# A three-layer graph convolution on one core: places for rows beside the ring in the first layer, and dense node ranges by layer five, eleven and eleven

### What is the reference?

```python
def _rgcn_conv(x, edge_index, edge_type, W, root, bias):
    src, dst = (edge_index[0], edge_index[1])
    x_src = x[src]
    out = x @ root + bias
    for r in range(N_REL):
        mask = (edge_type == r).astype(x.dtype)
        s = jax.ops.segment_sum(x_src * mask[:, None], dst, num_segments=N_NODES)
        c = jax.ops.segment_sum(mask, dst, num_segments=N_NODES)
        mean = s / jnp.maximum(c, 1.0)[:, None]
        out = out + mean @ W[r]
    return out
```

### What does the change do?

- `WINDOWS` goes from (5, 9, 9) to (5, 11, 11). Two more windows, of four groups each, are dense in layers two and three; layer two builds six windows instead of four. The ranks of windows 9 and 10 form a fourth phase ahead of the main loop.
- In the first layer 16 more groups have a place: twelve in xn and four in yst. FIRST = R + SPARE = 25 groups are gathered ahead of POOL's branch. `landed`, `rows_at`, `place_of` and `before_of` say where a group's rows lie, on which semaphore they land, and which group has to be consumed first.
- ACT waits for the sums of these 25 groups ahead of its first matrix (afull lies over xn) and ahead of the first E item of the main loop (yst).
- `schedule` knows the 25 places in layer one, and sets the first C item of that layer behind the sums of 25 groups.

```diff
-WINDOWS = (5, 9, 9)
+WINDOWS = (5, 11, 11)
...
         def step_pool():
             nonlocal pool
             n = len(arrive)
-            if n >= NS or (n >= R and n - R >= len(eaten)):
+            if n >= NS:
                 return False
-            pool = max(pool, eaten[n - R] if n >= R else 0.0) + ntile[n] * gather
+            before = n - R
+            if li == 0:
+                before = -1 if n < first else n - first if n < first + R else n - R
+            if before >= len(eaten):
+                return False
+            pool = max(pool, eaten[before] if before >= 0 else 0.0) + ntile[n] * gather
...
-            elif nx and (free or nx[0] != "G") and (n == NS or (nx[0] == "X" and not li) or due <= pe):
+            elif nx and (free or nx[0] != "G") and (nx[0] != "C" or li or n >= min(first, NS)) and (n == NS or (nx[0] == "X" and not li) or due <= pe):
...
-    layers = schedule(pl, R)
+    SPARE = NB * P // 512 + YS
+    FIRST = R + SPARE
+    layers = schedule(pl, R, FIRST)
...
+        s_spare = [sem(f"s_spare{i}") for i in range(SPARE)]
...
+        place_of = lambda n: n if n < R else (n - FIRST) % R
+        spare_of = lambda n: n - R if R <= n < FIRST else None
+        before_of = lambda n: n - FIRST if n < FIRST + R else n - R
+        NXN = SPARE - YS
...
-        AHEAD = min(R, sbase[1])
+        AHEAD = min(FIRST, sbase[1])
+
+        def landed(n):
+            return s_ring[place_of(n)] if spare_of(n) is None else s_spare[spare_of(n)]
+
+        def rows_at(n, i, m):
+
+            s = spare_of(n)
+            if s is None:
+                at = place_of(n) * 512 + i * P
+                return ring[0:m, at:at + P]
+            if s < NXN:
+                return xn[0:m, 4 * s + i, :]
+            return yst[0:m, s - NXN, i * P:(i + 1) * P]
 
         def gather(e, n):
             li, g = sgroups[n]
-            if n >= R:
-                e.wait_ge(q["s_pe"], n - R + 1)
+            if n >= FIRST:
+                e.wait_ge(q["s_pe"], before_of(n) + 1)
...
+            if n == NB:
+                e.wait_ge(q["s_pe"], FIRST)
...
                         if n == 0:
+
                             e.wait_ge(q["s_vio"], 1)
+                            e.wait_ge(q["s_pe"], FIRST)
```

More of the change, by code:

```diff
@@ L106, in constants, with schedule @@
     }
-def schedule(pl, R):
+def schedule(pl, R, first):
     land = 2.5
@@ L712, in rgcn_kernel @@
         for n, (_, g) in enumerate(sgroups):
-            ring_total[n % R] += 16 * len(tiles[g])
-            ring_need[n] = ring_total[n % R]
-        AHEAD = min(R, sbase[1])
+            if spare_of(n) is None:
+                ring_total[place_of(n)] += 16 * len(tiles[g])
+                ring_need[n] = ring_total[place_of(n)]
+            else:
+                ring_need[n] = 16 * len(tiles[g])
+        AHEAD = min(FIRST, sbase[1])
[9 more added lines that the diff above has]
+            return yst[0:m, s - NXN, i * P:(i + 1) * P]
         def gather(e, n):
             li, g = sgroups[n]
-            if n >= R:
-                e.wait_ge(q["s_pe"], n - R + 1)
+            if n >= FIRST:
+                e.wait_ge(q["s_pe"], before_of(n) + 1)
             for i, t in enumerate(tiles[g]):
                 m = rows_of[t]
-                at = (n % R) * 512 + i * P
-                e.indirect_dma_start(ring[0:m, at:at + P], None, Y[li % 2],
+                e.indirect_dma_start(rows_at(n, i, m), None, Y[li % 2],
                                      bass.IndirectOffsetOnAxis(ap=idxc[0:m, t:t + 1], axis=0)
-                                     ).then_inc(s_ring[n % R], 16)
+                                     ).then_inc(landed(n), 16)
         def gpsimd_engine(e):
@@ L883, in pe_fast @@
                         o = sum_cols(e, li, it)
-                        e.wait_ge(s_ring[n % R], ring_need[n])
+                        e.wait_ge(landed(n), ring_need[n])
                         for i, t in enumerate(tiles[g]):
                             m = rows_of[t]
-                            at = (n % R) * 512 + i * P
-                            last = e.matmul(o, ring[0:m, at:at + P], S[0:m, n % NS, i, :],
+                            last = e.matmul(o, rows_at(n, i, m), S[0:m, n % NS, i, :],
                                             start=(i == 0), stop=(i == len(tiles[g]) - 1))
@@ L1664, in general @@
                 for n in range(AHEAD):
-                    e.wait_ge(s_ring[n], ring_need[n])
+                    e.wait_ge(landed(n), ring_need[n])
                 e.wait_ge(q["s_yev"], NB)
```

### Where does the old version spend its time?

The page is one execution under the profiler, slowest core; times in us unless marked ns, Lnnn a source line. Parts: engine busy times, 40 slices in busy tenths (PEclk is TensorE's granted clock), DMA queues, the critical chain, the costliest instruction groups (busy, mean ns, idle before and its releaser), DMA issues.

```text
span 2212.4 us, 27610 instructions
## 1 busy us (share of the span) xinstructions
PE 1596.0 (72%) x7831; PEld 1141.3 (52%) x7831; DVE 1241.2 (56%) x4096; ACT 1003.9 (45%) x1499; POOL 1552.5 (70%) x1506
## 2 busy tenths in 40 slices
PE   6602767879898885558999887886567777877643
PEld 3301434545565554347777555554356666666532
DVE  4887988989986663223248776553133232433343
ACT  4400002446676781146667676682244454544200
POOL 0182888777777777747777777777377777777774
PEclk9855667989999996679999999998688898889855
DMA  6310222334444453267774444454465565666431
GB/s 203 139 30 18 58 67 69 109 106 134 131 161 149 152 174 112 81 206 224 218 223 152 147 151 144 152 169 147 127 204 169 169 188 169 197 188 189 118 87 49
DMA packets 164847, 314.28 MB, mean 142 GB/s; under 512 B 34816, under 2 KB 85120, under 8 KB 164692
## 3 DMA queue, kind: packets, MB, share of 16 engines
q1 hardware_dynamic: 113096, 210.74, 28.1%
q0 software_dynamic: 47936, 98.12, 17.0%
q10 hardware_dynamic: 3660, 3.60, 0.6%
HBM read 206.52 MB, written 105.80 MB: 141 GB/s over the span
## 4 chain that ended last, share of the span: by engine, by line
POOL 53%; issue 18%; PE 11%; DVE 9%; DMA 5%; ACT 1%; ACTq 1%; DVEq 0%; SPq 0%; POOLq 0%
POOL ring L724 53%; DMA aring<-a_dram 3%; PE psD L970 2%; PE psY L764 2%; DMA ring<-ytab,idxc 1%; PE psRB L888 1%; PE psB L970 1%; DVE rows L1197 1%; ACT afull L1046 1%; DVE S L1347 1%; PE psGR L888 1%; DVE V L1382 1%; DVE V L1398 1%; PE psT L764 1%; ACTq L1016 1%
## 5 line engine op out<-in xcount | busy, mean ns | idle before, releaser
L724 POOL DMA_INDIRECT ring<-ytab,idxc x1498 | 1549.5, 1034 | 638.7 <-issue 450.0
L970 PE MATMUL psD<-afull,xs 128*128 128x512 f32 (+1 forms) x1666 | 573.9, 472 | 57.9 <-ACT afull L1046 29.3
L1347 DVE TENSOR_SCALAR S<-iota,relc,wc 128x128 f32<-128x128 f32 x1498 | 420.7, 365 | 114.5 <-PE psGR L888 73.2
L1046 ACT ACTIVATE afull<-aring 128x1024 fp32r<-128x1024 f16 (+1 forms) x350 | 345.9, 1032 | 209.5 <-DMA aring<-a_dram 140.0
L970 PEld LDWEIGHTS psD<-afull,xs 128*128 128x128 f32 (+1 forms) x1666 | 332.6, 207 | 128.6 <-issue 31.9
L888 PE MATMUL psRB<-S,ring 128*128 128x128 f32 x1516 | 250.5, 317 | 171.4 <-DMA ring<-ytab,idxc 168.5
L888 PE MATMUL psGR<-S,ring 128*128 128x128 f32 x1480 | 241.1, 316 | 175.1 <-DMA ring<-ytab,idxc 163.1
L888 PEld LDWEIGHTS psRB<-S,ring 128*128 128x128 f32 x1516 | 225.9, 224 | 209.1 <-issue 158.7
L888 PEld LDWEIGHTS psGR<-S,ring 128*128 128x128 f32 x1480 | 219.9, 224 | 209.1 <-issue 162.9
L1074 ACT ACTIVATE aring<-afull 128x1024 f16<-128x1024 f32 (+1 forms) x225 | 234.1, 1040 | 21.0 <-ACT afull L1070 0.7
L1070 ACT ACTIVATE afull<-psT 128x512 fp32r<-128x512 f32 x295 | 171.6, 593 | 103.8 <-PE psT L986 101.5
(11 more groups left out here) (197 smaller groups left out, 1470.0 us busy)
## 6 DMA issues: line engine op xcount, KB each, us to landing
aring<-a_dram SPq DMA_DIRECT2D x168, 512.0 KB
a_dram<-aring SPq DMA_DIRECT2D x108, 512.0 KB
ytab<-yst SPq DMA_DIRECT2D x144, 256.0 KB
ring<-ytab,idxc POOLq DMA_INDIRECT x1498
hrows<-yst SPq DMA_DIRECT2D x96, 64.0 KB
xst<-hrows SPq DMA_DIRECT2D x24, 256.0 KB
xst<-in_x SPq DMA_DIRECT2D x12, 256.0 KB
yst<-in_x SPq DMA_DIRECT2D x11, 256.0 KB, 4.2
```

The source lines that it names most:

```text
L724: e.indirect_dma_start(ring[0:m, at:at + P], None, Y[li % 2], bass.IndirectOffsetOnAxis(ap=idxc[0:m, t:t + 1], axis=0)).then_inc(s_ring[n ...
L970: last = e.matmul(bank[:], xs[0:m, s, i, :], a, start=(i == 0 and s == 0), stop=(i == NB - 1 and s == 1))
L1046: e.activation(afull[:, n % AF, 0:m, :], aring[:, cc % AS, o:o + m, :], ACT.Copy).then_inc(q["s_cv"], 1)
L1347: last = e.tensor_scalar(S[:, n % NS, i, :], iota[:], relc[:, t:t + 1], wc[:, t:t + 1], ALU.is_equal, ALU.mult)
```

### How long did it take before?

| | us |
|---|---|
| median of 3 runs | 2215.41 (2212.78 to 2215.83) |
| the profiled execution | 2214.16 |
| its span, first to last instruction | 2212.4 |
| mean granted clock of PE, share of full speed | 0.841 |

### What happened to the run time?

The edit saved 2.3% of the run time.

The changed kernel takes 2163.29 us (median of 9 runs) against 2213.69 for the kernel before (10 runs): a ratio of 0.977, 95% interval 0.976 to 0.978, or 50 us less. 2183 was forecast. One of the nine took 2294.32 us at a granted clock of 0.681, against 0.873 to 0.880 in the others, and the ratio leaves it out. The profiled execution has a span of 2157.1 us, 55.3 under that of the kernel before.

| stretch, us | before | after | difference | forecast |
|---|---|---|---|---|
| to the first gather | 99.3 | 101.4 | +2.0 | 0 |
| layer one, to the restart | 860.6 | 841.1 | -19.5 | -17 |
| layer two, to the restart | 635.6 | 641.2 | +5.6 | +22 |
| layer three, to the last gather | 596.3 | 555.3 | -40.9 | -36 |
| behind it | 20.6 | 18.1 | -2.5 | 0 |

What follows compares the result with a forecast made beforehand. POOL was taken as today's bound, with PE taking over in layer two. Layer one -17, layer two +22 and layer three -36 sum to -31, from the median of 2215.4 (profiled execution 2214.2) to 2183 us; range 2130 to 2250.

Steps and rivals of the forecast that it cites:

- The hole of layer one: POOL's 40.3 us wait in layer one is filled, less 15.6 locked by VectorE and 7.3 for new ranks: gain 17 us.
- The fourth phase: Ahead of layer one's main loop, ranks of windows 9 and 10 cost POOL 7.3 us; their delay, some 17, is covered.
- PE takes over: In layer two PE, not POOL, sets the built windows: 658 us against 635.6, a loss of 22.
- 207 to the fifth close: Layer two's start to its fifth window close, bound by loads: 207 us instead of 211, with eight sums fewer.
- 413 for the six windows: Layer two's six built windows take 68.8 us each, 413 in all, without ring waits and with fewer sums.
- 38 for the end: After layer two's last close: today's 26.6 us plus 12 for ten late blocks, 38 us.
- Layer three: POOL still bounds it: 442 gathers at 1.258, 556 us against 596, less 4 for waiting gathers: gain 36.
- loads that starve the ring: Rival: layer three's windows at 48 us leave ten groups behind, 603 us instead of 556; 2226 in all, chance 0.09.
- The slower one: Rival: layer two's built windows keep today's mean of 81.0 us, a loss of 95; 2256 in all, chance 0.20.
- POOL as the only bound of layer two: Rival: POOL stays layer two's bound, 442 x 1.285 + 26.6 = 594.6, a gain of 41; 2120 in all, chance 0.12.
- the run ahead gains nothing: Rival: late matrices refill the ring in layer one, POOL waits later for what it saved; 2200 in all, chance 0.10.
- A group's sums: In layer two each group's sums take PE 4 x 0.165 = 0.66 us, used to shorten the loaded and built windows.

Runs made afterwards that it cites:

- the places alone: Changed kernel with WINDOWS put back to (5, 9, 9), only the 16 new places kept: 2190.59 us, 0.988 of the kernel before.
- with ten: Changed kernel with WINDOWS (5, 10, 10), one dense window less in layers two and three: 2157.08 us, 0.973 of the kernel before.
- the three alone: Changed kernel with layer two's low product, half its conversions or every fourth gather left out, one per run: 2161.07, 2155.60 and 2148.24 us.
- all together: Changed kernel with low product, half the conversions and every fourth gather of layer two left out at once: 2120.61 us, 0.956 of the kernel before.

### Why the prediction came out as it did

- **The hole of layer one.** -17 forecast, -19.5 measured, and -25.1 where no fourth phase follows. The gathers of 10.21 and 5.06 us stand beside the third phase's scan and multiplication as argued, and the fourth phase's locks are the gathers of 3.21 and 4.11 us. The whole-instruction lock that the Trainium skill describes ("SBUF — State Buffer", section "Who interferes with whom") fits these numbers too: 10.21 us beside a scan of 10.37. The mechanism held. The fourth phase was forecast to cost 7.3 us by its locks and to be covered otherwise, and it costs 5.6 (841.1 against 835.5) where it takes 17.7 uncovered; this held too. That the size came within 3 us is in part luck: POOL's gathers took 24.6 us less than before (815.5 against 840.1), and the restart behind them 25.6 us instead of 20.5, where the forecast had no change. With the places alone the two are 29.0 less and 3.9 more. No run shows why the restart is longer.
- **Layer two: "PE takes over".** This is the step that failed. Its terms were 207 to the fifth close (204.3 measured), 413 for the six windows (404.8) and 38 for the end (32.1), each a little too large, so +22 became +5.6. But the reason given was wrong: taking PE's work away gave nothing, nor did ScalarE's, nor both. POOL stayed a bound beside them. It was expected to wait for psGR and psRB all through, and it waited 15.6 us over the whole kernel, most of it in the loaded windows and none in the built ones beyond its ordinary step. That the sum still came within 17 us is in part luck: PE, ScalarE and POOL happen to need times for a built window that lie close together, and the ring covers most of the difference. What the profile before did show and I passed over: PE waited 38.5 us for gathers in three of the four windows, and I took that off as if POOL would then be ahead for good. The order hands out 14 groups with each window, and 14 groups are some 74 us of POOL at the 1.33 us measured there.
- **The end of layer two.** The late blocks and the last window behind POOL's last gather were foreseen, but only as a term of 38 us. They are what the eleventh window costs: 57 us from last gather to restart, against 24 with ten.
- **Layer three.** -36 forecast, -40.9 measured, 1.256 us a gather as before. The 4 us set aside for loads that starve the ring were not needed; that rival does not hold, at 37 to 42 us a window behind the second close.
- **Rivals.** The slower one wanted 81 us a built window, and they took 67.5. POOL as the only bound of layer two (594.6) did not come either: its gathers took 584.3 us where 442 x 1.285 is 568, and the next layer started 57 us behind the last one and not 26.6, as the dense part outlasted it. That the run ahead gains nothing is refuted by the places alone, which took 25.1 us off layer one.

One term of layer two was mis-sized apart from that. A group's sums were put at 4 x 0.165 = 0.66 us, but the trace of the kernel before has two products to a tile, 1516 in the earlier trace rows and 1480 more for psGR, on 1498 tiles:

```profile
L888 PE MATMUL psGR<-S,ring 128*128 128x128 f32 x1480 | 241.1, 316 | 175.1 <-DMA ring<-ytab,idxc 163.1
```

These are 491.6 us for 374.5 groups, or 1.31 us a group. The new list has 30 sums ahead of the fifth close, five fewer than before, and a mean of 13.5 in a built window. With 1.31 us the same working gives 204 and 400 us instead of 207 and 413, against 204.3 and 404.8 measured.

Of the 24 us between the forecast difference (-31) and that of the profiled executions (-55), 16 lie in layer two and 5 in layer three.

### What carries over to other kernels?

When several engines follow one written order, a busy share of over 90% on one of them does not make it the bound: relieve it alone, and see whether the time falls. Nor does a relief that saves nothing clear the engine: here the three alone gave -3, 1 and 5 us of 405, and all together 36. A buffer between a producer and a consumer of nearly equal rates hides which of them is slower for as long as it is neither full nor empty, so work out how many items the order asks for in each stage and what they take at the producer's rate in that stage. Work that is moved off the slowest engine should go where others have room: here the eleventh window, built in the second layer, cost about what it saved, and built in the third it saved 11 us.

### What was not expected of the hardware?

In layer three a loaded window ran at a higher granted clock after the change. The one from 1719.3 to 1776.1 before took 44.27 us of PE busy for 203 products at a granted clock of 0.85, a mix of its two levels of 1.2 and 2.4 GHz; the one from 1756.4 to 1796.0 after took 33.34 for 179 at 1.00, which is 2.4 GHz throughout, so 218 ns each became 186, although the products of 512 columns, 98 in either window, are a greater share of the 179. In the first PE stood idle for 12.5 of 56.8 us, in the second for 6.3 of 39.6. As POOL sets the length of this layer, no run shows what the higher clock is worth in time. The DMA engines were busy for 0.73 of that window at 220 GB/s, where it had been 0.60 at 175, and POOL's gathers became no dearer (1.256 us each in layer three, 1.258 before).
